# Second attention of a fused two-layer block: the first pair of maxima moves from behind the first score to behind the third

## The chip, the cores and the metric

One Trainium2 chip, one of its cores. The metric is the device time of one execution in microseconds, as the median of several runs. The engines are named as in the profile: PE (TensorE, matmuls), PEld (its weight loads), DVE (VectorE), ACT (ScalarE), POOL (GpSimd), SP (SyncE, which here only issues DMAs).

## The reference, cut to what matters

The input is 16 sequences of 512 tokens with 128 features. Layer 0 is an attention with 4 heads and a mixture of 16 experts, layer 1 an attention with 16 query heads and 4 key heads of 8 features each and a mixture of 8 experts. The change touches only the attention of layer 1:

```python
q = (x_norm @ w_q) -> 16 heads of 8;  k, v -> 4 heads of 8;  q, k times a rotary factor
qkt  = einsum("brkqa,bkca->brkqc", q5, k) / sqrt(128)
attn = softmax(qkt, axis=-1)
s    = einsum("brkqc,bkca->brkqa", attn, v)
out  = s + s @ w_o
```

## The kernel before

The program runs in four stages, one after the other: attention 0, experts 0, attention 1 (the function `layer1_attention`, from about 591 to 1502 us of the profiled execution) and experts 1. Stages are separated only by what they wait for.

**Tiling of attention 1.** A sequence is one batch `b` (0 to 15). It has 16 steps `s`: step `s` takes head group `g = s // 4` (four heads `hl` = 0 to 3) and key tile `kt = s % 4` (128 keys). Per step there are:

- four scores (`scores`, matmul L1800): keys by 512 queries, one bank of PSUM each, into the ring `ps_e` of three banks. The softmax shift is inside the product, so ACT only takes the exponential (`exps`, L1498) and writes `pt`.
- the value products of the step before (`values`, L1813): eight recorded matmuls, each 32 columns wide.
- two pairs of maxima (`maximum`, which calls `score_max`, L1830): the same scores with queries as rows, computed eight steps ahead (`AHEAD = 8`), two matmuls of 64 rows in a pair, into the ring `ps_mx` of three banks. DVE takes the maximum over each bank (`row_max`, L1594). These maxima, turned by `max_columns` (L1895) and negated by `shifts` (L1603, L1605) on DVE, are sent by SP into the row of `qst` that shifts the later scores.
- at most one piece of side work in the bank `ps_j`: at the end of the step `token_rows`, `s_rows`, `s_project`, `project` (L1857), `k_columns`, `q_columns`, `max_columns` or `ranks`, and in step 7 `x_rows` just behind the first pair of maxima.

**Order.** Every engine runs a list written out by hand; the order of the lists is the order of execution, and semaphores hold them together. The PE list of a step is: score 0, pair 0, (in step 7 `x_rows`,) score 1, score 2, values of the step before, pair 1, score 3, side work. DVE's list of a step is `row_max` of pair 0, some small work, `row_max` of pair 1, some small work. The small work of DVE stands mostly in steps 15 and 0 to 5: `slots`, `choose`, `shifts`, `normalise`, `statistics`, `one_hot`, `moments`, `output`.

**The waits of PE in a step.** Two rings bind PE to the other engines, both with three banks:

```python
pe.wait_ge(exp_done, 64 * b + n if b or n else 1)   # scores: number n waits for exponential n - 3
pe.wait_ge(mx_done, 64 * b + 2 * m + 1)             # score_max: a pair waits for the first maximum of the pair before
pe.wait_ge(exp_done, 4 * gs + 6)                    # values: all four exponentials of their step
```

(`exp_done` and `mx_done` start at 2.) Maxima are made in steps up to the middle of the last batch; its last eight steps have none.

POOL gathers and combines the rows of the batch after the next (`gather` L1335, `combine` L1346 to L1350), which DVE's `statistics` (L1685) in step 2 reads.

Of the kernel before, what the change touches and what calls it, by code (L numbers as in the profile page):

```python
# [181 lines left out]
def batch(i, o):  # L182

    return 2 * i + o, i + o // 2, o % 2
# [8 lines left out]
def flags(i, o):  # L193

    static = isinstance(i, int)
    return (not (static and o == 0), *(not (static and o >= NB - n) for n in (1, 2, 3)))
# [906 lines left out]
def q_head(g, hl):  # L1103

    return hl % 2 * H1 // 2 + 2 * g + hl // 2


def k_head(hl):

    return hl % 2 * KV1 // 2 + hl // 2  # L1110
# [7 lines left out]
def e_bank(n):  # L1118

    return n % RING  # L1120
# [7 lines left out]
def layer1_attention(nc, k, ys_d, base_d, meta_d, rf_d, rows2_d, qparts_d, kparts_d, we1_d):  # L1128
# [6 lines left out]
    with ExitStack() as ctx:  # L1135
# [69 lines left out]
        with nc.Block() as block:  # L1205
# [584 lines left out]
            def _(pe):  # L1790
                def scores(i, o, s, hl):
                    b, h, p = batch(i, o)
                    g, kt, n = s // 4, s % 4, HL * s + hl
                    if kt == 0 and hl == 0:
                        if s == 0 and isinstance(b, int) and b == 0:
                            pe.wait_ge(const_in, 48)
                        pe.wait_ge(sh_in[g % 2], 64 * (2 * b + g // 2 + 1))
                    pe.wait_ge(exp_done, 64 * b + n if b or n else 1)
                    rows = SCORE_ROWS[hl % 2]
                    nc.tensor.matmul(ps_e[:, e_bank(64 * b + n)], kex[rows, p, k_head(hl), kt * P:(kt + 1) * P],  # L1800
                                     qst[rows, p, q_head(g, hl), :], start=True, stop=True).then_inc(s_ps, 1)

                def values(i, o, s):
                    b, h, p = batch(i, o)
                    gs = 16 * b + s
                    kt = s % 4
                    pe.wait_ge(exp_done, 4 * gs + 6)
                    if kt == 0:
                        pe.wait_ge(ov_sb, 4 * b + s // 4)
                    if s == 0:  # L1810
                        pe.wait_ge(v_ready, b + 1)
                    for hl in range(HL):
                        last = nc.tensor.matmul(ps_v[32 * hl:32 * (hl + 1), :], vp[:, p, kt, hl, :], pt[:, s % 4, hl, :],  # L1813
                                                start=kt == 0, stop=kt == NT - 1)
                    last.then_inc(pv, 1)

                def score_max(i, o, m):
                    b, h, p = batch(i, o)
                    g, qt = m // 8, m % 4
                    first = isinstance(b, int) and b == 0  # L1820
                    if m == 0:
                        pe.wait_ge(k_in[p], 16 * 7 * (h + 1))
                        if first:
                            pe.wait_ge(q_half, 16 * 7)
                    if m == (16 if first else 0):
                        pe.wait_ge(q_in[p], 16 * 7 * (h + 1))
                    pe.wait_ge(mx_done, 64 * b + 2 * m + 1)
                    for par in range(2):
                        rows, hl = MAX_ROWS[par], 2 * (m // 4 % 2) + par
                        last = nc.tensor.matmul(ps_mx[:, m_bank(64 * b + 2 * m + par)], qst[rows, p, q_head(g, hl), qt * P:(qt + 1) * P],  # L1830
                                                kex[rows, p, k_head(hl), :], start=True, stop=True)
                    last.then_inc(mx_ps, 1)

                def maximum(i, o, s, j):

                    m = s + AHEAD
                    if m < 16 or flags(i, o)[1]:
                        score_max(i, o + m // 16, 2 * (m % 16) + j)
# [6 lines left out]
                def x_rows(free, i, o):  # L1845
                    b, h, p = batch(i, o)
                    pe.wait_ge(*free)
                    pe.wait_ge(xn_ready, b + 1)
                    transposes(lambda t: xn[:, p, t, :], xT_ps)
                    return xT_sb, b + 1  # L1850
# [11 lines left out]
                def k_columns(free, i, o):  # L1862
                    b, h, p = batch(i, o)
                    pe.wait_ge(*free)
                    pe.wait_ge(qk_ready, b + 1)
                    transposes(lambda t: qk[:, t, P:2 * P], kT_ps)
                    return kT_sb, b + 1
# [23 lines left out]
                def max_columns(free, i, o, g):  # L1891
                    b, h, p = batch(i, o)
                    pe.wait_ge(*free)
                    pe.wait_ge(mx_done, 16 * (4 * b + g + 1) + 2)
                    nc.tensor.transpose(ps_j[:, 0:P], mx[:, g % 2, :], k.ident[:]).then_inc(mt_ps, 1)  # L1895
                    return sh_ready, 4 * b + g + 1

                def token_rows(free, i, o, g):
                    b, h, p = batch(i, o)
                    pe.wait_ge(*free)  # L1900
                    pe.wait_ge(ov_sb, 4 * b + g + 1)
                    transposes(lambda t: ov[:, t * P:(t + 1) * P], ot_ps)
                    return ot_sb, 4 * b + g + 1

                def s_rows(free, i, o):
                    b, h, p = batch(i, o)
                    pe.wait_ge(*free)
                    pe.wait_ge(ot_sb, 4 * (b + 1))
                    transposes(lambda t: sall[:, t, :], sT_ps)
                    return sT_sb, b + 1  # L1910

                def s_project(free, i, o):
                    b, h, p = batch(i, o)
                    pe.wait_ge(*free)
                    pe.wait_ge(sT_sb, b + 1)
                    for t in range(NT):
                        last = nc.tensor.matmul(ps_j[:, t * P:(t + 1) * P], sT[:, t * P:(t + 1) * P], k.wo1[:],
                                                start=True, stop=True)
                    last.then_inc(wo_ps, 1)
                    return wo_sb, b + 1  # L1920

                def body(i, o):
                    prev, nxt, nxt2, nxt3 = flags(i, o)
                    b = batch(i, o)[0]
                    free = (rank_used, b + 1) if prev else (qT_sb, 2)
                    for s in range(16):
                        scores(i, o, s, 0)
                        maximum(i, o, s, 0)
                        if s == 7 and nxt2:
                            free = x_rows(free, i, o + 2)  # L1930
                        scores(i, o, s, 1)
                        scores(i, o, s, 2)
                        if s > 0:
                            values(i, o, s - 1)
                        elif prev:
                            values(i, o - 1, 15)
                        maximum(i, o, s, 1)
                        scores(i, o, s, 3)
                        if s in (0, 4, 8):
                            free = max_columns(free, i, o, s // 4 + 1)  # L1940
                        if s == 1 and prev:
                            free = token_rows(free, i, o - 1, 3)
                        if s == 2 and prev:
                            free = s_rows(free, i, o - 1)
                        if s == 3 and prev:
                            free = s_project(free, i, o - 1)
                        if s in (5, 10, 14):
                            free = token_rows(free, i, o, s // 5 - 1 if s < 14 else 2)
                        if s == 7 and nxt2:
                            free = project(free, i, o + 2, 0)  # L1950
                        if s == 9 and nxt2:
                            free = project(free, i, o + 2, 1)
                        if s == 11 and nxt2:
                            free = k_columns(free, i, o + 2)
                        if s == 12 and nxt:
                            free = max_columns(free, i, o + 1, 0)
                        if s == 13 and nxt2:
                            free = q_columns(free, i, o + 2)
                        if s == 15 and nxt:
                            free = ranks(free, i, o + 1)  # L1960
# [18 lines left out]
                free = k_columns(free, 0, 1)  # L1979
                q_columns(free, 0, 1)  # L1980
                bodies(pe, body)
                values(0, NB - 1, 15)
                free = token_rows((ot_sb, 4 * NB - 1), 0, NB - 1, 3)
# [93 lines left out]
```

## Time and profile before

| | |
|---|---|
| median of 3 runs | 1712.58 us (1707.9 to 1719.13) |
| profiled execution | 1716.45 us, its span 1714.5 us |
| granted TensorE clock, whole span | 0.927 |
| busy in the span | PE 1481.0, PEld 732.4, DVE 1178.8, ACT 945.8, POOL 843.9 us |
| attention 1 | first score 655.5 us, last value products about 1502 us |

The span runs from the first to the last instruction; 1.95 us of the profiled execution lie outside it. A batch of attention 1 in the middle of the stage takes 52.84 us from the value products of one step to those of the same step in the next batch.

### The profile page before, as it was taken

Reading aid. Unit: us, or ns where it says so; the run is one execution under the profiler, and the core shown is the slowest. Engines: PE = TensorE matmul, PEld = TensorE weight load, DVE = VectorE, ACT = ScalarE, POOL = GpSimd, SP = SyncE. Lnnn points to the kernel's source line nnn. Section 1 sums busy time; section 2 is a strip of 40 time slices with the busy share of each in tenths; the row PEclk is TensorE's granted clock in tenths of the full one; section 3 lists DMA queues with packets and bytes.
Section 4 is the critical chain, followed back from the end, with each engine's and each line's share of the span. In section 5 each row is a group of like instructions: output and inputs, shape, how many; then the busy total and the mean of one; then the engine's idle time right before and its main releaser. Section 6 shows DMA issues by size and latency. Waiting matters only on the chain. (4 is left out here: it accounts for less than half of the span.)

```text
span 1714.5 us, 29957 instructions
## 1 busy us (share of the span) xinstructions
PE 1481.0 (86%) x9401; PEld 732.4 (43%) x9488; DVE 1178.8 (69%) x3107; ACT 945.8 (55%) x1805; POOL 843.9 (49%) x989
## 2 busy tenths in 40 slices
PE   3989998878999337999999999999999999939996
PEld 1444444435999312333333333333333332229996
DVE  3666657645333456889999888998899989614443
ACT  2444445433444104777777777778777777812221
POOL 4777777741400336455665555655556531004444
PEclk9998879977999756999999999999999999969998
DMA  1111111116999512122222112221122211247772
GB/s 37 49 52 47 45 47 50 44 60 172 304 303 300 155 55 59 50 60 61 76 71 59 58 54 74 71 60 56 57 71 74 62 34 42 72 162 223 236 239 67
DMA packets 144966, 165.77 MB, mean 97 GB/s; under 512 B 29073, under 2 KB 115217, under 8 KB 142649
## 3 DMA queue, kind: packets, MB, share of 16 engines
q1 hardware_dynamic: 92377, 74.76, 14.7%
q10 hardware_dynamic: 38608, 58.62, 11.1%
q0 software_dynamic: 13824, 30.47, 5.8%
q8 instruction: 78, 1.28, 0.3%
q14 instruction: 79, 0.65, 0.1%
HBM read 111.93 MB, written 51.30 MB: 95 GB/s over the span
## 5 line engine op out<-in xcount | busy, mean ns | idle before, releaser
L1594 DVE TENSOR_REDUCE c_mx<-c_ps_mx 128x1 f32<-128x512 f32 x1024 | 650.1, 684 | 87.5 <-PE c_ps_mx L1830 74.7
L1498 ACT ACTIVATE c_pt<-c_ps_e 128x512 f32<-128x512 f32 x1024 | 567.1, 601 | 190.4 <-PE c_ps_e L1800 125.5
L1800 PE MATMUL c_ps_e<-c_qst,c_kex 74*128 74x512 bf16 (+1 forms) x937 | 317.7, 387 | 7.2 <-issue 3.0
L1813 PE MATMUL c_ps_v<-c_pt,c_vp 128*32 128x512 f32 x2048 | 274.1, 607 | 1.1 <-ACT c_pt L1498 0.7
L1335 POOL DMA_INDIRECT c_gy<-ys,mt x128 | 123.9, 968 | 275.9 <-PE c_ps_v L1813 129.4
L1830 PE MATMUL c_ps_mx<-c_kex,c_qst 64*128 64x512 bf16 x1024 | 204.2, 395 | 58.9 <-DVE c_mx L1594 32.2
L1830 PEld LDWEIGHTS c_ps_mx<-c_kex,c_qst 64*128 64x128 bf16 x1024 | 49.3, 93 | 368.0 <-DVE c_mx L1594 311.6
L1000 PE MATMUL f_ps_h<-f_xT,f_w 128*128 128x256 f32 x800 | 195.6, 384 | 0.2 <-DVE f_xT L1066 0.2
L560 ACT ACTIVATE a_pt<-a_ps_s,temp 128x1024 f32<-128x1024 f32 (+3 forms) x128 | 112.0, 883 | 144.1 <-PE a_ps_s L654 104.8
L1000 PEld LDWEIGHTS f_ps_h<-f_xT,f_w 128*128 128x128 f32 x800 | 144.6, 193 | 15.6 <-issue 0.6
L502 POOL DMA_INDIRECT xs<-a_xn,a_meta x128 | 132.8, 1037 | 36.1 <-issue 32.3
L1010 PEld LDWEIGHTS f_ps_y<-f_w,f_h 128*128 128x128 f32 x1120 | 144.1, 192 | 6.2
L1010 PE MATMUL f_ps_y<-f_w,f_h 128*128 128x128 f32 x1120 | 144.4, 275 | 0.0
L1428 POOL DMA_INDIRECT rows<-c_row,c_bsl x64 | 63.8, 997 | 159.1 <-PE c_ps_v L1813 127.2
L1800 PEld LDWEIGHTS c_ps_e<-c_qst,c_kex 74*128 74x128 bf16 (+1 forms) x1024 | 78.5, 97 | 130.1 <-ACT c_pt L1498 75.4
L953 POOL DMA_INDIRECT out<-f_y,f_x x80 | 76.5, 957 | 115.5 <-DVE f_y L1084 103.0
L651 PE MATMUL a_ps_s<-a_qT,a_kT 32*128 32x128 f32 (+3 forms) x512 | 124.3, 565 | 4.7 <-ACT a_pt L560 4.5
L1031 ACT ACTIVATE f_h<-f_ps_h,f_w 128x256 f32<-128x256 f32 x160 | 68.4, 473 | 90.4 <-PE f_ps_h L1000 89.5
L1027 ACT ACTIVATE f_g<-f_ps_h 128x256 f32<-128x256 f32 x120 | 46.0, 383 | 122.2 <-PE f_ps_h L1000 98.8
L1088 DVE TENSOR_TENSOR f_y<-f_ps_y,f_w 128x256 f32<-128x256 f32 x80 | 34.0, 425 | 98.1 <-PE f_ps_y L1010 98.1
L1076 DVE TENSOR_TENSOR f_h<-f_ps_h,f_g 128x256 f32<-128x256 f32 x120 | 50.8, 425 | 65.9 <-ACT f_g L1027 51.7
L1813 PEld LDWEIGHTS c_ps_v<-c_pt,c_vp 128*32 128x32 f32 x2048 | 40.4, 108 | 109.4 <-issue 59.0
(227 smaller groups left out, 1947.1 us busy)
## 6 DMA issues: line engine op xcount, KB each, us to landing
f_w<-in_we ACTq DMA_DIRECT2D x80, 321.0 KB, 4.5
f_w<-in_we ACTq DMA_DIRECT2D x37, 576.0 KB
c_qst<-qparts SPq DMA_DIRECT2D x75, 192.0 KB
f_x<-rows SPq DMA_DIRECT2D x40, 257.0 KB, 3.6
f_x<-xs SPq DMA_DIRECT2D x80, 128.0 KB, 4.5
ys<-f_y ACTq DMA_DIRECT2D x80, 128.0 KB, 4.3
qparts<-c_qp SPq DMA_DIRECT2D x16, 384.0 KB
x<-in_x SPq DMA_DIRECT2D x16, 256.0 KB, 3.4
```

The source lines that it names most:

```text
L502: nc.gpsimd.indirect_dma_start(xs_d, bass.IndirectOffsetOnAxis(ap=meta[:, b % 2, c * NT + t:c * NT + t + 1], axis=0), xn[:, b % RX, t, :], ...
L560: nc.scalar.activation(pt[:, kt % 2, 2 * pr:2 * pr + 2, 0:n], ps_s[:, u % 2, :, 0:n], ACT.Exp, bias=k.temp[:, 3:4], scale=k.temp[:, 1:2]). ...
L651: nc.tensor.matmul(ps_s[:, u % 2, j, 0:L - kt * P], kT[r, b % 2, kt * P:(kt + 1) * P], qT[r, b % 2, kt * P:L], start=True, stop=False)
L953: nc.gpsimd.indirect_dma_start(ys_d, bass.IndirectOffsetOnAxis(ap=x[:, q, t, 2 * D:ROW].bitcast(U32), axis=0), y[:, q, t, :], None).then_i ...
L1000: last = nc.tensor.matmul(ps_h[u][:, n, :], w[q][:, col:col + P], xT[:, q % 2, :], start=True, stop=True)
L1010: last = nc.tensor.matmul(ps_y[q % 2][:, t * D:(t + 1) * D], h[:, q % 2, c, t * P:(t + 1) * P], w[q][:, col:col + D], start=c == 0, stop=c ...
L1335: nc.gpsimd.indirect_dma_start(gy[:, p, n, :], None, ys_d, bass.IndirectOffsetOnAxis(ap=mt[:, p, n:n + 1], axis=0)).then_inc(gathered[p], 16)
L1498: nc.scalar.activation(pt[:, s % 4, hl, :], ps_e[:, e_bank(64 * b + n)], ACT.Exp, scale=QSCALE).then_inc(exp_done, 1)
L1594: nc.vector.tensor_reduce(mx[:, g % 2, col:col + 1], ps_mx[:, m_bank(64 * b + 2 * m + par)], AX, ALU.max).then_inc(mx_done, 1)
L1800: nc.tensor.matmul(ps_e[:, e_bank(64 * b + n)], kex[rows, p, k_head(hl), kt * P:(kt + 1) * P], qst[rows, p, q_head(g, hl), :], start=True, ...
L1813: last = nc.tensor.matmul(ps_v[32 * hl:32 * (hl + 1), :], vp[:, p, kt, hl, :], pt[:, s % 4, hl, :], start=kt == 0, stop=kt == NT - 1)
L1830: last = nc.tensor.matmul(ps_mx[:, m_bank(64 * b + 2 * m + par)], qst[rows, p, q_head(g, hl), qt * P:(qt + 1) * P], kex[rows, p, k_head(hl ...
```

## The change

In each step the first pair of maxima is issued behind score 2 instead of behind score 0. The PE list of a step becomes: score 0, (in step 7 `x_rows`,) score 1, score 2, pair 0, values of the step before, pair 1, score 3, side work. No instruction is added or removed, the rings and all waits are the same, and the lists of the other engines are not touched.

```diff
                     for s in range(16):
                         scores(i, o, s, 0)
-                        maximum(i, o, s, 0)
                         if s == 7 and nxt2:
                             free = x_rows(free, i, o + 2)
                         scores(i, o, s, 1)
                         scores(i, o, s, 2)
+                        maximum(i, o, s, 0)
                         if s > 0:
                             values(i, o, s - 1)
```

## Rows read from the trace of the kernel before

**Rows 1.** The page: busy time, and the costliest group (busy us, mean ns | idle before).

```profile
PE 1481.0 (86%) x9401; PEld 732.4 (43%) x9488; DVE 1178.8 (69%) x3107; ACT 945.8 (55%) x1805; POOL 843.9 (49%) x989
...
L1594 DVE TENSOR_REDUCE c_mx<-c_ps_mx 128x1 f32<-128x512 f32 x1024 | 650.1, 684 | 87.5 <-PE c_ps_mx L1830 74.7
```

**Rows 2.** Busy time by stretch: six steps, then ten steps, of one batch.

```profile
core 0: us, PE busy (x) PEld busy (x) DVE busy (x) ACT busy (x) POOL busy (x), PEclk, DMA share, GB/s
1193.79:1214.57 20.78, 18.82 (x117) 6.24 (x118) 20.27 (x63) 14.71 (x28) 13.53 (x18) 1.00 0.33 101
1214.57:1246.63 32.06, 30.94 (x196) 10.13 (x199) 27.71 (x52) 26.14 (x52) 16.84 (x19) 1.00 0.14 41
```

**Rows 3.** Who waited for whom, 740 to 1460 us: us, times, longest.

```profile
PEld c_ps_mx L1830 <- DVE c_mx L1594: 258.6, 377, 2.6
...
ACT c_pt L1498 <- PE c_ps_e L1800: 105.6, 165, 2.5
...
DVE c_mx L1594 <- PE c_ps_mx L1830: 53.1, 131, 1.0
```

**Rows 4.** Timeline, weight loads, a step with short side work: start, us, what.

```profile
1222.48 0.10 PEld L1830 LDWEIGHTS c_ps_mx<-c_kex,c_qst 64*128 64x128 bf16 x2 [0.84 <-DVE c_mx L1594]
1222.81 0.10 PEld L1800 LDWEIGHTS c_ps_e<-c_qst,c_kex 128*128 128x128 bf16 x1 [0.23 <-ACT c_pt L1498]
...
1223.04 0.10 PEld L1800 LDWEIGHTS c_ps_e<-c_qst,c_kex 74*128 74x128 bf16 x1
1223.66 0.10 PEld L1830 LDWEIGHTS c_ps_mx<-c_kex,c_qst 64*128 64x128 bf16 x2 [0.53 <-DVE c_mx L1594]
1223.99 0.11 PEld L1800 LDWEIGHTS c_ps_e<-c_qst,c_kex 128*128 128x128 bf16 x2 [0.23 <-ACT c_pt L1498]
1224.53 0.16 PEld L1813 LDWEIGHTS c_ps_v<-c_pt,c_vp 128*32 128x32 f32 x8 [0.43 <-issue]
1225.52 0.10 PEld L1830 LDWEIGHTS c_ps_mx<-c_kex,c_qst 64*128 64x128 bf16 x2 [0.84 <-DVE c_mx L1594]
```

**Rows 5.** Timeline of DVE beside rows 4.

```profile
1222.92 2.48 DVE L1594 TENSOR_REDUCE c_mx<-c_ps_mx 128x1 f32<-128x512 f32 x4 [0.50 <-PE c_ps_mx L1830]
1225.32 0.27 DVE L1603 TENSOR_SCALAR c_shb<-c_ps_j 16x128 bf16<-16x128 f32 x1
1225.62 0.28 DVE L1605 SCALAR_TENSOR_TENSOR c_shb<-c_ps_j,c_shb 16x128 bf16<-16x128 f32 x1
```

**Rows 6.** Timeline, weight loads, the next step, with a projection.

```profile
1225.85 0.10 PEld L1800 LDWEIGHTS c_ps_e<-c_qst,c_kex 128*128 128x128 bf16 x1 [0.23 <-ACT c_pt L1498]
1225.96 0.65 PEld L1857 LDWEIGHTS c_ps_j<-w,c_xnT 128*128 128x128 f32 x4
1226.59 0.10 PEld L1800 LDWEIGHTS c_ps_e<-c_qst,c_kex 74*128 74x128 bf16 x1
1227.06 0.10 PEld L1830 LDWEIGHTS c_ps_mx<-c_kex,c_qst 64*128 64x128 bf16 x2 [0.38 <-DVE c_mx L1594]
1227.38 0.11 PEld L1800 LDWEIGHTS c_ps_e<-c_qst,c_kex 128*128 128x128 bf16 x2 [0.23 <-issue]
1227.92 0.16 PEld L1813 LDWEIGHTS c_ps_v<-c_pt,c_vp 128*32 128x32 f32 x8 [0.43 <-issue]
1228.92 0.10 PEld L1830 LDWEIGHTS c_ps_mx<-c_kex,c_qst 64*128 64x128 bf16 x2 [0.84 <-DVE c_mx L1594]
```

**Rows 7.** Timeline, weight loads, last batch, where steps have no maxima.

```profile
1490.95 0.10 PEld L1800 LDWEIGHTS c_ps_e<-c_qst,c_kex 74*128 74x128 bf16 x1 [0.68 <-ACT c_pt L1498]
1491.28 0.16 PEld L1813 LDWEIGHTS c_ps_v<-c_pt,c_vp 128*32 128x32 f32 x8 [0.23 <-issue]
1492.27 0.33 PEld L1800 LDWEIGHTS c_ps_e<-c_qst,c_kex 128*128 128x128 bf16 x3 [0.84 <-ACT c_pt L1498]
1493.35 0.10 PEld L1800 LDWEIGHTS c_ps_e<-c_qst,c_kex 74*128 74x128 bf16 x1 [0.75 <-ACT c_pt L1498]
```

**Rows 8.** Timeline, weight loads, step 7: a pair of maxima followed by transposes.

```profile
1111.07 0.10 PEld L1830 LDWEIGHTS c_ps_mx<-c_kex,c_qst 64*128 64x128 bf16 x2 [0.74 <-issue]
1111.39 0.42 PEld L1842 LDWEIGHTS c_ps_j<-ident,c_xn 128*128 128x128 f32 x4 [0.23 <-issue]
```

**Rows 9.** Groups by line, 740 to 1460 us: busy us, mean ns of one.

```profile
L1830 PE MATMUL c_ps_mx<-c_kex,c_qst 64*128 64x512 bf16 x872 | 170.0, 387 | 32.4 <-DVE c_mx L1594 18.2 <-issue 9.5
```

**Rows 10.** Timeline of ACT beside rows 7.

```profile
1492.70 0.60 ACT L1498 ACTIVATE c_pt<-c_ps_e 128x512 f32<-128x512 f32 x1 [0.33 <-PE c_ps_e L1800]
```

**Rows 11.** Timeline of POOL and DVE, step 2 of a batch: the combined rows and their reader.

```profile
1149.32 1.27 POOL L1350 TENSOR_TENSOR c_x<-c_gsum,xb 128x512 f32<-128x512 f32 x1
...
1150.90 0.86 DVE L1685 BATCH_NORM_STATS2 c_stats<-c_x 128x6 f32<-128x128 f32 x4
```

## The prediction

> **What bounds the kernel now.** The list of a step is repeated 256 times in one stage, so I looked for the stage and then for the step. The page comes first: DVE is busy for 69% of the span [rows 1], which says nothing yet, because that share is an average over four stages. The busy time by stretch says more. One batch of the second attention takes 52.84 us. Its first part, six steps (from the value products issued in step 0 to those issued in step 6), takes 20.78 us with DVE busy for 20.27 of them: DVE is full there. The other ten steps take 32.06 us, and DVE is busy for only 27.71 of them, ACT for 26.14 [rows 2]. The clock of PE is 1.00 in both, the upper of its two levels.
>
> The view of waits names two pairs in both directions. PE's loads for maxima waited 258.6 us for DVE, DVE waited 53.1 us for maxima, ACT waited 105.6 us for scores [rows 3]. Large sums on both sides of a ring mean that neither partner is full all the time, and that only the timeline tells which wait ends last. The reader is to take from it the starts of PEld, because PE's list is in order and each load stands where PE really got to.
>
> **A plain step**, from pair 1 to pair 1 [rows 4]: pair 1 at 1222.48, score 3 at 1222.81 (0.33 later), score 0 at 1223.04, pair 0 at 1223.66, score 1 at 1223.99 (0.33), values at 1224.53 (0.54 for scores 1 and 2), the next pair 1 at 1225.52 (0.99). Together 3.04 us. The idle part is in front of pair 0, and it is DVE's: the reduction of pair 1 starts at 1222.92, 0.44 behind the load; four in a row take 2.48 us [rows 5], and with 0.68 us for a single one [rows 1] the other three add 0.60 each. So the first maximum is out at 1223.60, and pair 0 starts at 1223.66. Pair 1 to pair 0 takes 0.44 + 0.68 + 0.06 = 1.18 us at least, and 1.18 + 0.33 + 0.54 + 0.99 = 3.04 is the step.
>
> **A full step** is the next one, with a projection: from 1225.52 to 1228.92, 3.40 us, and no wait in it. Pair 0 stands 1.54 behind pair 1, later than the 1.18 that DVE needs, and PE works through [rows 4, 6]. Its terms are 0.33 for pair 1, 0.68 for the projection, 0.32 from pair 0 to score 1, 0.54, 1.00, and 0.53 for scores 3 and 0 with the load in front of pair 0.
>
> **What the change does, part by part.** No instruction is added. Pair 0 goes past scores 1 and 2. No DMA moves, and no entry of the lists of SP and POOL; in step 7 the four transposes of the token rows now come before pair 0.
>
> First, a switch goes away. The array changes between three shapes (64 rows, full, 32 columns). Behind a switch the weight load is not hidden: two scores between pair 0 and the values take 0.54 [rows 6], that is two times 0.22 and 0.10 for the uncovered load; and the 0.33 of a lone score in front of values (1490.95 to 1491.28) has the same 0.10 in it [rows 7]. Before, a step has five switches: pair 1, scores, pair 0, scores, values, pair 1. After, it has four. So a full step should lose 0.10 us, if values directly behind a pair start as early as a score does. The trace of before does not show a pair followed by values. Its nearest rows are a pair followed by a score, 0.32 and 0.33 [rows 4, 6], and a pair followed by full-array transposes, 0.32 [rows 8]. Both followers need all rows of the array, as values do, so I take 0.32. The bound below is 0.22, the cost of a score with its load hidden. The bound above is 0.49: the modelled end of a maximum, 0.387 [rows 9], and 0.10 for a load behind it.
>
> Beside the row (0.32 behind a pair, whatever followed) stands a rule of the Trainium skill: "TensorEngine Tiling (Array Packing)", section "Tiling Modes", says that changing the tiling mode drains the engine. Read as a fixed price for each change it agrees with the 0.10 for one switch fewer; read as the time until both matmuls of the pair are out, it speaks for the upper end, because the new change alters rows and columns at once. It is then the rival of the slower side below.
>
> Second, DVE's place in the plain step. Pair 0 no longer follows 1.18 behind pair 1, but behind three scores. That would be soon enough, were it not for the other ring. Score 2 waits for the exponential of score 3 of the step before. The last batch shows this, since its steps have no maxima and so already have the order of the new kernel: score 3 loads at 1492.27, its exponential starts at 1492.70 and takes 0.60, and score 2 loads at 1493.35 [rows 7, 10]. That is 1.08 us from score 3 to score 2. In the kernel before, the wait for DVE covered it. The new plain step is then 1.08 (score 3 to score 2), 0.32 (score 2 to pair 0), 0.32 (pair 0 to values), 0.99, 0.32 (pair 1 to score 3): 3.03 us against 3.04. DVE gets its pairs more evenly, at 1.72 and 1.31 us, but the wait has only moved from DVE's ring to ACT's, and nothing is gained.
>
> Third, side work in the new step. What PE does between score 3 and score 2 now hides behind the 1.08. With 0.45 us of transposes the way is 0.67 + 0.22 + 0.22 = 1.11, just over 1.08, so the step stays full and gets its 0.10: 3.16 becomes 3.06. A projection step goes from 3.40 to 3.30.
>
> Fourth, DVE's small work between pair 0 and pair 1. The shifts take 0.57 there [rows 5]. Before, the gap from pair 0 to pair 1 was 1.86 (1223.66 to 1225.52), against 1.20 of reductions, and the shifts fitted into the 0.66 between [rows 4, 5]. After, that gap is 1.31 and has 0.11 left. The shifts now push the reduction of pair 1 back by 0.46; but the following gap has 1.72 less 1.20, 0.52, and takes it up. This cover is just enough in the ten steps. Were it gone, the price would be these 0.46 in steps 9 and 13, 0.9 per batch.
>
> **The sum for a batch.** Of the ten steps, seven are full (two projections at 3.40, four at 3.16, and the one with the token transposes at 3.52) and three are plain (3.04): 3.52 + 6.80 + 12.64 + 9.12 = 32.08, the 32.06 of rows 2. Seven times 0.10 is 0.70. The six steps are DVE's own: 20.27 of 20.78 busy, and the same work has to be done. They can give 0.51 at most, if every gap closes; they can cost about as much where a pair comes late behind the small work. I take 0. POOL's chain for the next rows (gathers, combination, statistics) hangs on value products of step 14, and runs beside all this; its result is ready at 1150.59 and DVE takes it at 1150.90, 0.31 later [rows 11]. The steps between are shorter by 0.1 to 0.4, so it may cost up to 0.1 per batch. I take 0.1.
>
> So 0.60 per batch. Fourteen batches have the full side work; the fifteenth has only two such steps with transposes (0.2), and the last has none. 14 × 0.60 + 0.2 = 8.6 us. The profiled execution is 1716.45 us; 1716.45 - 8.6 = 1707.9, a factor of 0.995. On the median of the runs, 1712.58, that is 1704 us. The other three stages don't change.
>
> **The rivals.**
>
> *A: values behind a pair pay their own load.* 0.42 in place of 0.32. Then the full steps gain nothing and every plain step loses 0.10: 3 × 0.10 × 14 = 4.2, and about 20 further steps in the last two batches, 2 us. 1712.6 + 6 = 1719 us. For it: no row shows this neighbourhood. Against it: three followers of other kinds all stand at 0.32.
>
> *B: slower, by the drain of the pair in front of the values.* The place is every step, pair 0 to values; the price is 0.17 (0.49 against 0.32) or more. The ten steps then cost 10 × 0.17 - 0.70 = 1.0 us per batch, 14 us in all, and 24 steps of the last batches 4 us: 18 us, 1731 us. It decides from 0.165 on: below that the loss is under 17 us, 1%. For it speaks that the pair's second matmul may still be in flight and that values use other columns; against it the same rows as against A. If DVE's steps pay too, up to 6 × 0.17 is added, another 14 us.
>
> *C: ACT's ring does not bind, and DVE stays fed.* If score 2 could go when PE reaches it, the plain step would be all PE's: 0.32 + 0.32 + 0.22 + 0.22 + 0.22 + 0.32 + 0.99 = 2.61, which is 0.43 less, three times a batch, 1.3; with 0.70 and up to 0.51 in DVE's steps it makes 2.5 per batch, 37 us over 15 batches: 1675 us. Against it stands the 1.08 in the last batch, measured in the same order [rows 7, 10].
>
> *D: nothing moves.* POOL's chain or DVE's part takes back what the ten steps give: 1712 us.
>
> **How the numbers follow.** I give my forecast 0.60, A 0.13, B 0.10, C 0.07, D 0.10. A difference of 1%, 17 us, is about what can be told from no change here. Faster by over 1% is C and the corner of my forecast in which a pair costs only 0.22 (a further 0.10 in the ten steps, 14 us, so 23 in all): 0.10. Slower by over 1% is B: 0.10. The rest, 0.80, is within 1%. The likeliest time is 1704 us. The range goes from 1694 (the 0.51 in DVE's steps added over 15 batches, and some scatter of the runs) to 1721 (A with scatter); outside are B and C and little else.
>
> **What the changed profile would show.** Pair 0 to values: 0.32, or 0.42, or 0.49. In plain steps PE's idle time stands in front of score 2, released by ACT, 1.08 behind score 3, and no longer in front of pair 0; the sum of waits of maxima loads for DVE falls. The projection step is 3.30, the plain step 3.03. The six steps are still about 20.8 with DVE full. The ten steps are 31.4. The prediction is wrong if pair 0 to values is not 0.32, if shifts hold PE up in the ten steps, or if the six steps change by more than 0.5.

## The result, and the profile after

Over 31 runs of each the changed kernel takes 1723.05 us in the median, the kernel before 1711.88 us. The ratio is 1.0066, with a 95% interval of 1.0046 to 1.0085: slower by about 11 us, where 8.6 us less were forecast. The forecast of 1704 us and its range up to 1721 both missed.

The profiled execution takes 1723.07 us, span 1721.0 us, against 1716.45 and 1714.5. All of that difference lies in the second attention: from the first value products to the last (starts of their weight loads) it was 839.1 us and is 845.8. The 11 us of the medians and the 6.7 of this stage fit together: the profiled execution of the kernel before lay 4.6 us above the median of its runs, that of the changed kernel on it.

The first view is the same as in [rows 2], of the changed kernel: busy time of the six steps and then of the ten steps of the same batch.

```profile
core 0: us, PE busy (x) PEld busy (x) DVE busy (x) ACT busy (x) POOL busy (x), PEclk, DMA share, GB/s
1143.64:1164.87 21.23, 18.63 (x119) 6.61 (x119) 20.36 (x62) 14.04 (x28) 13.79 (x19) 1.00 0.33 99
1164.87:1196.82 31.95, 30.64 (x197) 10.79 (x198) 27.90 (x52) 25.96 (x52) 16.56 (x18) 1.00 0.15 40
```

The six steps grew from 20.78 to 21.23 us here (20.93 to 21.58 in the mean of thirteen batches), and DVE is no longer full in them. The ten steps stayed (32.06, 31.95), where 31.4 was forecast. A sum hides two effects here, so the starts of the value products have to be read one by one. This is the time from one to the next, by the number of the first, in a batch in the middle of the stage (the ninth after the first), worked out from the timelines. Value products k are issued in step k + 1, so gap k begins in step k + 1 and holds that step's side work:

```
                 0    1    2    3    4    5    6    7    8    9   10   11   12   13   14   15
before        3.16 3.44 3.85 3.43 3.15 3.52 3.40 3.04 3.39 3.16 3.16 3.04 3.15 3.16 3.04 3.75
changed       3.52 3.05 4.29 3.52 3.52 3.05 3.29 3.04 3.81 3.05 3.06 3.04 3.51 3.06 3.04 3.33
```

Seven gaps are as forecast: 9, 10 and 13 (3.05 for 3.16), 6 (3.29 for 3.40), and the plain 7, 11 and 14 (3.04). Gap 5, with the token transposes of step 7 (`x_rows`), fell by 0.47. Gaps 15, 1, 2 and 3 belong to the six steps, which the prediction took only as a whole: they moved by -0.42, -0.39, +0.44 and +0.09. That gap 2 grew stays open; it is 4.29 with the shifts first too, so it is not the wait below. Gaps 0, 4, 8 and 12 grew by 0.36, 0.37, 0.42 and 0.36. They are every fourth one, those that begin in steps 1, 5, 9 and 13, and in these steps DVE makes the shifts. The timeline of weight loads shows a plain step and then the projection step (those of rows 4 and 6):

```profile
1172.21 0.10 PEld L1830 LDWEIGHTS c_ps_mx<-c_kex,c_qst 64*128 64x128 bf16 x2 [0.84 <-DVE c_mx L1594]
1172.53 0.10 PEld L1800 LDWEIGHTS c_ps_e<-c_qst,c_kex 128*128 128x128 bf16 x1 [0.23 <-issue]
...
1173.61 0.10 PEld L1800 LDWEIGHTS c_ps_e<-c_qst,c_kex 74*128 74x128 bf16 x1 [0.64 <-ACT c_pt L1498]
1173.93 0.10 PEld L1830 LDWEIGHTS c_ps_mx<-c_kex,c_qst 64*128 64x128 bf16 x2 [0.23 <-DVE c_mx L1594]
1174.25 0.16 PEld L1813 LDWEIGHTS c_ps_v<-c_pt,c_vp 128*32 128x32 f32 x8 [0.23 <-issue]
1175.25 0.10 PEld L1830 LDWEIGHTS c_ps_mx<-c_kex,c_qst 64*128 64x128 bf16 x2 [0.84 <-DVE c_mx L1594]
1175.57 0.10 PEld L1800 LDWEIGHTS c_ps_e<-c_qst,c_kex 128*128 128x128 bf16 x1 [0.23 <-ACT c_pt L1498]
1176.21 0.64 PEld L1857 LDWEIGHTS c_ps_j<-w,c_xnT 128*128 128x128 f32 x4 [0.54 <-DVE c_shb L1605]
...
1178.06 0.16 PEld L1813 LDWEIGHTS c_ps_v<-c_pt,c_vp 128*32 128x32 f32 x8 [0.23 <-issue]
1179.06 0.10 PEld L1830 LDWEIGHTS c_ps_mx<-c_kex,c_qst 64*128 64x128 bf16 x2 [0.84 <-DVE c_mx L1594]
```

The plain step is the forecast to a hundredth: score 3 at 1172.53, score 2 at 1173.61 (1.08 later, released by ACT), pair 0 at 1173.93 (0.32), values at 1174.25 (0.32), pair 1 at 1175.25. The next step is not: the projection starts 0.64 behind score 3, where it followed within 0.11 in rows 6, and its releaser is the second operation of the shifts. DVE beside it:

```profile
1174.37 1.29 DVE L1594 TENSOR_REDUCE c_mx<-c_ps_mx 128x1 f32<-128x512 f32 x2 [0.43 <-PE c_ps_mx L1830]
1175.57 0.27 DVE L1603 TENSOR_SCALAR c_shb<-c_ps_j 16x128 bf16<-16x128 f32 x1
1175.88 0.28 DVE L1605 SCALAR_TENSOR_TENSOR c_shb<-c_ps_j,c_shb 16x128 bf16<-16x128 f32 x1
```

The shifts stand in DVE's list behind the maxima of pair 0. Pair 0 comes later, so they end at 1176.16, 0.59 us after PE has loaded score 3 and could go on to the side work. `max_columns` leaves the turned maxima in `ps_j`, the one bank of side work, and the next side work waits, `pe.wait_ge(*free)`, until both operations of the shifts have read it. The view of waits (740 to 1460 us) has this group as large; the last fence is of the kernel before, which has no such line for PEld.

```profile
PEld c_ps_j L1842 <- DVE c_shb L1605: 22.2, 39, 0.7
...
PE c_ps_j L1842 <- DVE c_shb L1605: 14.9, 39, 0.7
...
PEld c_ps_j L1857 <- DVE c_shb L1605: 7.0, 13, 0.5
```
```profile
PE c_ps_j L1842 <- DVE c_shb L1605: 2.1, 13, 0.2
```

### The profile page after: what moved, and what is told of

Same layout as the page of the kernel before. It is cut to its first block and busy times, and to the rows that moved or that the text cites. A ratio compares the mean times of both kernels' runs of the same rounds, so it can differ in the third digit from the quotient of the medians.

```text
span 1721.0 us, 29957 instructions
## 1 busy us (share of the span) xinstructions
PE 1471.9 (86%) x9401; PEld 746.7 (43%) x9488; DVE 1183.5 (69%) x3107; ACT 931.8 (54%) x1805; POOL 844.4 (49%) x989
## 3 DMA queue, kind: packets, MB, share of 16 engines
q8 instruction: 78, 1.28, 0.3%
## 5 line engine op out<-in xcount | busy, mean ns | idle before, releaser
L1498 ACT ACTIVATE c_pt<-c_ps_e 128x512 f32<-128x512 f32 x1024 | 553.7, 605 | 204.3 <-PE c_ps_e L1800 132.8
L1800 PE MATMUL c_ps_e<-c_qst,c_kex 74*128 74x512 bf16 (+1 forms) x937 | 292.5, 385 | 17.3 <-ACT c_pt L1498 4.0
L1800 PEld LDWEIGHTS c_ps_e<-c_qst,c_kex 74*128 74x128 bf16 (+1 forms) x1024 | 96.4, 97 | 166.9 <-ACT c_pt L1498 99.9
L414 DVE RECIPROCAL a_rs<-a_ps_d 128x512 f32<-128x512 f32 x16 | 53.6, 3352 | 29.5 <-PE a_ps_d L666 21.8
```

Source lines behind the costliest of these rows:

```text
L1498: nc.scalar.activation(pt[:, s % 4, hl, :], ps_e[:, e_bank(64 * b + n)], ACT.Exp, scale=QSCALE).then_inc(exp_done, 1)
```

## The experiments

Theory H says that the loss is this wait for the bank of side work. Its rival R says that the shifts push back the maxima of pair 1 and the ring of maxima then holds PE. Each ratio is against executions of the kernel before from the same series; most kernels ran 10 times, the bank given free earlier 4 times, the shifts last twice, pair 0 behind score 1 six times. All stage times below go from the first value products to the last; all gaps are starts of value products in a middle batch.

**The shifts first.** DVE's list of a step, PE's list as in the changed kernel:

```diff
+                        if s in (1, 5, 9):
+                            shifts(i, o, s // 4 + 1)
+                        if s == 13 and nxt:
+                            shifts(i, o + 1, 0)
                         if more:
                             row_max(i, oo, 2 * m)
...
-                        if s in (1, 5, 9):
-                            shifts(i, o, s // 4 + 1)
...
-                        if s == 13 and nxt:
-                            shifts(i, o + 1, 0)
```

> The changed kernel, but DVE makes the shifts of steps 1, 5, 9 and 13 ahead of the maxima of pair 0 instead of behind them. Theory H (the side-work bank is held): in the changed kernel the projection or the transposes of these steps wait until the shifts have read that bank, and the shifts wait for the late pair 0. With the shifts first the gaps behind value products 4, 8 and 12 fall from 3.52, 3.81 and 3.52 us to 3.06, 3.30 and 3.06, the one behind value products 0 from 3.5 to 3.97 to about 3.1 to 3.5; the ten steps from 31.94 to 31.0, the six from 21.65 to about 20.8; 26 us less than the changed kernel, 15 us less than the kernel before (0.991). Theory R (the shifts push the maxima of pair 1 back, and the ring of maxima holds PE): DVE has the same work ahead of the same maxima, the gaps stay over 3.4 us and the time stays near the changed kernel's, 1.007.

Measured: 0.9918 against the kernel before (0.9873 to 0.9962); the stage takes 822.1 us, 23.7 less than with the change alone and 17.0 less than before. Gaps 4, 8 and 12 are 3.05, 3.29 and 3.20, gap 0 is 3.34. No wait for `c_shb` is left. Busy time of the six and the ten steps, and the projection step:

```profile
1130.88:1151.47 20.59, 18.42 (x118) 6.61 (x118) 20.17 (x62) 14.03 (x28) 13.51 (x18) 1.00 0.34 102
1151.47:1182.60 31.13, 30.23 (x198) 10.80 (x199) 27.89 (x52) 25.87 (x52) 16.86 (x19) 1.00 0.14 41
```
```profile
1162.18 0.10 PEld L1800 LDWEIGHTS c_ps_e<-c_qst,c_kex 128*128 128x128 bf16 x1 [0.23 <-ACT c_pt L1498]
1162.18 0.76 PEld L1857 LDWEIGHTS c_ps_j<-w,c_xnT 128*128 128x128 f32 x4
```

The projection follows score 3 at once, with the same work ahead of pair 1's maxima on DVE. That speaks for H and against R as the cause of the loss. What is left of the loss are small waits in the ring of maxima. Gap 12 keeps 0.15: in step 12 DVE copies rows (`keep_x1`) between the pairs, and everything behind is late. Gap 0 keeps 0.29: the maxima of pair 0 now stand behind the shifts and start 0.86 behind their load, and pair 1, which waits for the first of them, stands 1.28 behind the value products and not 0.99.

**The same move, with PE's list of before.**

> The same move of the shifts, but with PE's list of the kernel before. Theory H: there the side work waits for the shifts by less than 0.1 us, so there is nothing to win, and the maxima of pair 0 that now come 0.57 later have over half a us of room: the ten steps stay at 32.0 to 32.1 us, ratio 0.998 to 1.002. Theory R: the shifts now stand in the gap in which DVE was the bound (pair 1 to pair 0), so each of the four shift steps grows by up to 0.5 us, 1.01 or more.

Measured: 1.0026 (0.9986 to 1.0065), stage 840.1 us against 839.1, the ten steps 32.06 in the mean as before. So the place of the shifts is worth nothing by itself. It is worth 24 us only where pair 0 is late. R expected 1.01 or more.

**Pair 0 back behind score 0 in steps 1, 5, 9 and 13 alone**, DVE's list untouched:

```diff
+                        place = 0 if s in (1, 5, 9, 13) else 1 if s in () else 2
                         scores(i, o, s, 0)
+                        if place == 0:
+                            maximum(i, o, s, 0)
...
                         scores(i, o, s, 2)
-                        maximum(i, o, s, 0)
+                        if place == 2:
+                            maximum(i, o, s, 0)
```

> The changed kernel, but in steps 1, 5, 9 and 13 PE's list has pair 0 back behind score 0; DVE's list is untouched. Theory H: the shifts are early again where they matter, and the other twelve steps keep one switch fewer: gaps behind value products 4, 8, 12 of 3.06, 3.30 and 3.06 us, plain steps 3.04, the ten steps about 31.0, the six about 20.8, together 0.990 to 0.993. Theory R: gaps behind value products 4, 8, 12 fall too, since pair 0 and its maxima are early; this run alone does not tell the two apart, but it tells whether the gain of one switch is real: without it the time is that of the kernel before, 1.000.

Measured: 0.9946 (0.9916 to 0.9976), stage 824.1 us. Gaps 0, 4, 8 and 12 are 3.06, 3.05, 3.29 and 3.06. The early shifts and the dropped switch come together without an edit on DVE. The cost is in gap 11, 3.34 for 3.04, where pair 0 of step 13 stands early again but DVE is still at the copy of step 12, and in gap 15, which is back at 3.75. So the ten steps are 31.27 in the mean where 31.0 was expected. By its own expectation this run does not tell H from R, it shows that the gain of one switch is real.

**The bank given free earlier.** The changed kernel, with the bank copied to SBUF first:

```diff
-                    nc.vector.tensor_scalar(shb[:, g % 2, 0, :], src, -1.0, None, ALU.mult).then_inc(dve_sh, 1)
...
+                    nc.vector.tensor_scalar(shf[:], src, -1.0, None, ALU.mult).then_inc(dve_sh, 1)
...
+                    nc.vector.tensor_copy(shb[:, g % 2, 0, :], shf[:]).then_inc(dve_sh, 1)
...
+                    nc.vector.tensor_tensor(shb[:, g % 2, 1, :], shf[:], shb[:, g % 2, 0, :],
+                                            ALU.subtract).then_inc(sh_ready, 1)
...
-                    return sh_ready, 4 * b + g + 1
-                    return sh_ready, 4 * b + g + 1
+                    return dve_sh, 2 * (4 * b + g) + 1
```

> The changed kernel, but the shifts copy the side-work bank to SBUF first and give it free after this first of now three operations, instead of after the second of two. DVE gets some 0.2 us more work in front of pair 1's maxima, the bank is free 0.3 us earlier. Theory H: the gaps behind value products 0, 4, 8 and 12 fall by 0.3 us each, 1.2 per batch, 17 us in all: 0.997 against the kernel before. Theory R: the maxima of pair 1 come 0.2 us later still, the gaps grow by up to 0.2 us each, 1.012.

Measured: 1.031 (1.025 to 1.0371), far off either theory, stage 872.9 us. Gap by gap the reason shows. Gap 8 falls from 3.81 to 3.49, by the 0.3 that H expected, gap 4 from 3.52 to 3.30. But gap 12 is 3.81 in nearly every batch and gap 0 is between 3.2 and 6.4. All stretched operations of DVE stand in these two, where POOL is computing. DVE and POOL of this run, in one such place:

```profile
832.02 0.27 DVE L1604 TENSOR_SCALAR c_shf<-c_ps_j 16x128 f32<-16x128 f32 x1
832.33 1.92 DVE L1606 CAST c_shb<-c_shf 16x128 bf16<-16x128 f32 x1
834.28 1.37 DVE L1608 TENSOR_TENSOR c_shb<-c_shf,c_shb 16x128 bf16<-16x128 f32 x1
```
```profile
832.28 1.90 POOL L1347 TENSOR_TENSOR c_gy<-c_gy,mt 128x1024 f32<-128x1024 f32 x1 [2.34 <-DMA c_gy<-ys,mt]
834.25 1.26 POOL L1348 TENSOR_TENSOR c_gsum<-c_gy 128x512 f32<-128x512 f32 x1
835.59 1.26 POOL L1351 TENSOR_TENSOR c_x<-c_gsum,xb 128x512 f32<-128x512 f32 x1
```

The cast from SBUF, 0.24 us in the median of this run, takes 1.92 and ends 0.07 behind POOL's operation; the subtraction ends 0.14 behind the next one. The operation that reads PSUM (L1604) has its 0.27 every time. The run confirms H only in the two gaps in which POOL is quiet, and its total says something else. Gap 5, quiet too, rises from 3.05 to 3.42, and this is R's wait: pair 1 of step 6 waits 0.37 longer for DVE. The longer shifts make the maxima of pair 1 in step 5 late, the division of the token rows (L1617, L1619) stands behind them, and pair 0's maxima come last:

```profile
1183.98 1.27 DVE L1595 TENSOR_REDUCE c_mx<-c_ps_mx 128x1 f32<-128x512 f32 x2
1185.17 0.23 DVE L1617 RECIPROCAL c_rcp<-c_ps_j 128x16 f32<-128x16 f32 x1
1185.44 0.29 DVE L1619 TENSOR_TENSOR c_sall<-c_ps_j,c_rcp 128x128 f32<-128x128 f32 x1
1185.65 2.48 DVE L1595 TENSOR_REDUCE c_mx<-c_ps_mx 128x1 f32<-128x512 f32 x4
```
```profile
1185.02 0.16 PEld L1816 LDWEIGHTS c_ps_v<-c_pt,c_vp 128*32 128x32 f32 x8 [0.23 <-ACT c_pt L1499]
1186.38 0.10 PEld L1833 LDWEIGHTS c_ps_mx<-c_kex,c_qst 64*128 64x128 bf16 x2 [1.21 <-DVE c_mx L1595]
```

**The shifts last**, behind the maxima of pair 1:

> The changed kernel, with the shifts of steps 1, 5, 9 and 13 one place later still in DVE's list: behind the maxima of pair 1. Theory H: the side-work bank is given free about 1.3 us later (one more pair of reductions), so the gaps behind value products 0, 4, 8 and 12 become about 4.8 to 5.2 us; 5 us more per batch, 75 us in all, ratio to the kernel before about 1.05. Theory R: the shifts now stand where DVE has half a us of room and no longer push back pair 1's maxima; the gaps fall to 3.06 and 3.30 us and the time to 0.99.

Measured: 1.0584 (1.0494 to 1.0674); gaps 4, 8 and 12 are 4.84, 5.12 and 4.83 us, each 1.31 or 1.32 more than with the change alone: the two reductions of pair 1 (1.20) and the rest of their wait. Gap 0 is 4.8 to 5.4 (6.43 once). This is H's price at a second dose, and the opposite of R. The stage takes 943.2 us, 97 more than with the change alone where 75 were expected: in some batches gap 1 or gap 5 grows too, to 4.3 to 4.6.

**Pair 0 behind score 1, in all steps**, shifts first:

> Shifts first in DVE's list, and in PE's list pair 0 behind score 1 in every step. Both rings then wait at the same time: pair 0 at 1.18 us behind pair 1, score 2 directly behind it at 1.50, past the 1.41 that ACT's ring asks for; a plain step is 1.18 + 0.32 + 0.32 + 0.99 = 2.82 us in place of 3.04, but a full step has five switches again (3.16, 3.40). Theory H with the two-ring account: the ten steps about 31.5 us, the six 20.8, so about 0.990. If the plain step stays at 3.04 the account of the two rings is wrong.

Measured: 0.9912 (0.9876 to 0.9949), stage 827.3 us. The ten steps take 31.45 in the mean. The 2.82 is met in the batch before the last, in gaps 5 and 10, whose steps have no side work there. The three plain gaps of the other batches are longer. Gaps 7 and 11 take 2.95: value products 8 and 12 open a new group of heads and wait for ACT's copy of the last one (`ov_copy`, L1504). In all batches they load 0.11 or 0.12 behind the end of that copy, here 1153.62 to 1153.74:

```profile
1153.03 0.59 ACT L1504 ACTIVATE c_ov<-c_ps_v 128x512 f32<-128x512 f32 x1
```
```profile
1153.30 0.10 PEld L1800 LDWEIGHTS c_ps_e<-c_qst,c_kex 74*128 74x128 bf16 x1 [0.23 <-ACT c_pt L1498]
1153.74 0.19 PEld L1813 LDWEIGHTS c_ps_v<-c_pt,c_vp 128*32 128x32 f32 x8 [0.34 <-issue]
```

Gap 14 takes 2.92, with the ranks as side work. This is read from the timelines; no run takes the copy away. With it the account of two rings that wait side by side holds.

**Mixed:** pair 0 behind score 1 in steps 0, 9 and 13, behind score 2 in the others, shifts first:

> Shifts first in DVE's list; pair 0 behind score 1 in steps 0, 9 and 13, which close the three plain gaps, and behind score 2 in the thirteen others. By the account the full gaps are 3.05 and 3.29 us and the plain ones 2.82: the ten steps about 30.5 us, the six 20.8, 23 us less than the kernel before, 0.986 to 0.988, and 8 us less than the run with the shifts first alone. If a step of one kind beside a step of the other costs what it wins, the time is that of the run with the shifts first, 0.992.

Measured: 0.9905 (0.9867 to 0.9942), stage 820.5 us, the ten steps 30.93 where 30.5 was expected. The plain gaps 7 and 14 are 2.95 and 2.92 as in the run before, gap 11 is 3.12: its pair 0 waits for maxima that DVE starts only behind the copy of step 12. The stage is 1.6 us less than with the shifts first alone, where 8 were expected, and the two intervals overlap: the best of the runs by a hair.

## Why the prediction was wrong, point by point

*Pair 0 to values at 0.32, not 0.42 or 0.49:* right. It stands at 0.32 in the plain step above; rivals A and B are out.

*One switch fewer is 0.10 in a full step:* right. 3.16 became 3.05, 3.40 became 3.29, wherever no shift stands in the way. One full step was sized too small: the one with the token transposes in step 7 went from 3.52 to 3.05, 0.47 and not 0.10, because its wait for DVE went too. The sum had it among the steps in which PE never waits, but its pair 0 stood 1.18 behind pair 1, which is DVE's time.

*ACT's ring takes the place of DVE's in the plain step:* right, 1.08 from score 3 to score 2 and 3.04 in all. Rival C is out.

*The fourth step, DVE's small work:* here it failed. I followed the shifts along DVE's list only, to the maxima of pair 1, found that the next gap takes the delay up, and priced the loss of that cover at 0.46 in two steps. That price is near the measured loss by luck: it belongs to another wait. I did not ask who else waits for the shifts: the side work on PE, by the bank `ps_j`. The third step (side work hides behind the 1.08) took it that the side work can start right behind score 3, and put the wait for the bank at nothing. My own rows showed the edge. The shifts of rows 5 end at 1225.90, the projection of rows 6 loads at 1225.96, 0.11 behind score 3; I called that step free of waits. All four shift steps of the kernel before look so, and its view of waits has 2.1 us of this kind in 13 places. In the changed kernel the side work starts 0.64 behind score 3. Gaps 8 and 12, forecast at 3.30 and 3.06, came out at 3.81 and 3.52. Gaps 0 and 4 lie in the six steps, where I forecast no change, and came out at 3.52 to 4.16 and 3.52 for 3.16. Against 3.05, and 3.29 for the projection, that is 1.9 to 2.6 us per batch. With the shifts first, 23.7 us of the stage come back. The last line of the prediction had named two signs of being wrong that came true: shifts hold PE up in the ten steps, and the six steps changed by more than 0.5 (20.93 to 21.58 in the mean).

*The sum:* 0.60 per batch less was forecast. Without the shift wait the stage gives 17.0 us, twice the 8.6, mostly through step 7 and the six steps (20.93 to 20.77 in the mean). With the wait it costs 6.7 in the profiled execution, 11 in the median of all runs, and the sign turns. That the size stayed under 1%, to which I gave 0.80, is no merit: a gain and a larger loss nearly cancel.

*The rival on the slower side,* B, had the wrong place (pair 0 to values, in every step) and the wrong mechanism. None of mine was "an engine elsewhere in the list holds a buffer longer".

## What to carry to other kernels

When an instruction moves in one engine's list, follow not only who waits for it, but what stands behind its consumer in the consumer's list, and who waits for that. Here the chain ran from pair 0 to its maxima on DVE, to the shifts behind them, to the side work on PE. Each one-buffer tile (`ps_j`) deserves its own look: list the last reader of each use and the distance to the next writer; where the next writer starts within 0.1 us of the last reader's end (0.06 here, in the trace of before), a delay of the reader has next to nothing to hide in. And a reordered list can want the partner's list reordered with it: the two edits together gave 0.9918, while alone one gave 1.0066 and the other 1.0026, an interval that holds 1.

## What the runs showed of the hardware

DVE can be held up by POOL for the length of an instruction. In the run that gave the bank free early, 32 operations of DVE with all operands in SBUF were stretched past 0.45 us (the cast is 0.24 in the median, the subtraction 0.36), up to 1.92, and each ended 0.07 to 0.15 us behind the end of an arithmetic operation of POOL; none of the 64 that read PSUM took over 0.28. The Trainium skill, "SBUF — State Buffer", section "SBUF: two separate sides", has the rule: for some operations of DVE the port pair shared with POOL is a lock, held for a whole instruction. The trace agrees, with the 0.07 to 0.15 us above.

One thing stays open. In nine of the thirteen full batches of the changed kernel the maxima of pair 0 in step 1 start 0.85 to 1.08 us behind the load of their weights, not 0.44, released by PE. In all thirteen DVE ends the maxima before them 0.42 behind that load; in four it goes on at once, in nine it then stands idle for 0.42 or more:

```profile
824.82 0.10 PEld L1830 LDWEIGHTS c_ps_mx<-c_kex,c_qst 64*128 64x128 bf16 x2 [0.23 <-issue]
```
```profile
825.68 1.29 DVE L1594 TENSOR_REDUCE c_mx<-c_ps_mx 128x1 f32<-128x512 f32 x2 [0.44 <-PE c_ps_mx L1830]
```

This makes gap 0 3.93 to 4.16 in place of 3.52, about 4 us in all, a part of the loss that no run isolates and whose cause is not shown. The issues of POOL and SP around it stand at the same places in a batch with the delay and in one without.
